# Integer image pairs in the first convolution, threshold signs, and new ends of both convolutions

## The diff under test

- First convolution: ScalarE writes the high image as 16-bit integers in one pass from PSUM, the conversion rounding; the images are kept as int16. One square pass covers both images of a pair for the first 13 pairs, for the rest only the high one. VectorE adds the low image up while it writes it.
- GpSimd makes the entries of those 13 pairs; four further entries and six half-image moments are left to VectorE. Epsilon times the count is added to the sums of squares.
- The sign of the normalised image is a comparison with one threshold per channel, mean + std * (a number made ahead of gamma and beta); the sign of gamma goes into the second weights. The low and high images are compared in one instruction each, scaled at once; the placing pass is left out. The first pair is made in two pieces of rows.
- Second convolution: five low images go by moment instructions, not three; the subtraction for pair 14 is issued between the two halves of pair 15; batch norm 2 is scale and shift from three instructions after the power.
- The gamma and beta loads come earlier; warm-up matmuls between the convolutions go from 26 and 10 to 10 and 8.

```diff
-GAP_1, GAP_2 = (26, 10), 9
-
-LOW_SUMMED = range(1, LAST - 2, 2)
+GAP_1, GAP_2 = (10, 8), 9
+
+WHOLE = PAIRS - 3
+AHEAD = 4
+SIDE_STEPS = {6: (0,), 7: (1,), 8: (2, 3), 9: (4, 5), 10: (6,), 11: (7,), 12: (8,), 13: (9,)}
+
+LOW_BN = (0, 4, 8, LAST - 2, LAST)
+LOW_SUMMED = tuple(g for g in range(PAIRS) if g not in LOW_BN)
...
+            link(g_.memset(half[:, :], 0.5))
+            link(g_.memset(per_pixel[:, 0:2], 1.0 / T))
+            link(g_.memset(per_pixel[:, 2:], 1.0 / HALF))
+            link(g_.memset(moments[:, :, 0:1], float(2 * T)))
+            link(g_.memset(moments[:, 0:2, 0:1], float(T)))
...
-            def bn_rstd(i):
+
+            def bn_power(i, exponent):
                 pool.wait_ge(s_bnvar, i + 1)
-                g_.tensor_tensor(bnv[:, i, 1:2], bnv[:, i, 0:1], neg_half[:, 0:1], ALU.pow).then_inc(s_bnrstd, 1)
-
-            bn_rstd(0)
+                g_.tensor_tensor(bnv[:, i, 1:2], bna[:, i, 1:2], exponent, ALU.pow).then_inc(s_bnrstd, 1)
+
+            pool.wait_ge(s_upper, 2 * WHOLE)
+            pool.wait_ge(s_low, 2 * WHOLE)
+            whole, total = moments[:, AHEAD:summed1, :], sums[:, 0, AHEAD:summed1]
+            link(g_.tensor_scalar(lows[:, AHEAD:], lows[:, AHEAD:], 1.0 - 1.0 / HIGH, None, ALU.mult))
+            link(g_.tensor_tensor(total, total, lows[:, AHEAD:], ALU.add))
+            link(g_.tensor_scalar(whole[:, :, 1], total, 0.5 / T, None, ALU.mult))
+            link(g_.tensor_tensor(whole[:, :, 2], whole[:, :, 1], total, ALU.mult))
+            pool.wait_ge(s_sums[0], WHOLE)
+            g_.tensor_tensor(whole[:, :, 2], sums[:, 1, AHEAD:summed1], whole[:, :, 2], ALU.subtract).then_inc(s_whole, 1)
+
+            bn_power(0, half[:, 0:1])
...
-                a_.activation(cw[:, c, 0:8 * P], src[:, 0, :].bitcast(BF16), ACT.Copy, scale=4.0)
-                a_.activation(cw[:, c, 8 * P:], src[:, 1, 0:P // 2].bitcast(BF16), ACT.Copy,
-                              scale=4.0).then_inc(s_cwok, 1)
-
-            def round_high(c, g, h0=0, h1=2):
-
-                act.wait_ge(s_conv, 2 * (c * PAIRS + g) + h1)
+                if c:
+                    act.wait_ge(s_side, 8)
+                scale = gside[:, 0:1] if c else 4.0
+                a_.activation(cw[:, c, 0:8 * P], src[:, 0, :].bitcast(BF16), ACT.Identity, scale=scale)
+                a_.activation(cw[:, c, 8 * P:], src[:, 1, 0:P // 2].bitcast(BF16), ACT.Identity,
+                              scale=scale).then_inc(s_cwok, 1)
+
+            def round_high(g, h0=0, h1=2):
+
+                act.wait_ge(s_conv, 2 * (PAIRS + g) + h1)
                 a_.activation(halves_of(rounded[:, g % 2, :])[:, h0:h1], conv_ps[g % SLOTS_A][:, h0:h1, 0:HALF],
                               ACT.Copy, scale=1.0 / HIGH, bias=ROUND_EVEN).then_inc(s_rounded, h1 - h0)
 
-            def keep_high(c, g, h0=0, h1=2, total=None):
-
-                act.wait_ge(s_rounded, 2 * (c * PAIRS + g) + h1)
+            def keep_high(g, h0=0, h1=2):
+
+                act.wait_ge(s_rounded, 2 * g + h1)
                 a_.activation(halves_of(conv1[:, 2 * g + 1, :])[:, h0:h1], halves_of(rounded[:, g % 2, :])[:, h0:h1], ACT.Copy,
-                              bias=-ROUND_EVEN, accum_out=total).then_inc(s_upper, h1 - h0)
-
-            def square_sum(v, n):
-                return a_.activation(squares, v, ACT.Square, accum_out=sums[:, 1, n:n + 1])
+                              bias=-ROUND_EVEN).then_inc(s_upper, h1 - h0)
 
             squared = [0]
 
-            def high_squares(g):
+            def high_integers(g, h0=0, h1=2):
+
+                act.wait_ge(s_conv, 2 * g + h1)
+                at = sums_1(g, h0)
+                a_.activation(halves_of(conv1i[:, 2 * g + 1, :])[:, h0:h1], conv_ps[g % SLOTS_A][:, h0:h1, 0:HALF],
+                              ACT.Copy, scale=1.0 / HIGH, accum_out=sums[:, 0, at:at + 1]).then_inc(s_upper, h1 - h0)
+
+            def squares_1(v, n, size):
+
+                k = squared[0]
+                if k > 1:
+                    act.wait_ge(s_sums[0], k - 1)
+                squared[0] += 1
+                a_.activation(squares1[:, k % 2, 0:size], v, ACT.Square, accum_out=sums[:, 1, n:n + 1]).then_inc(s_sums[0], 1)
+
+            def pair_squares(g):
+
                 act.wait_ge(s_upper, 2 * g + 2)
-                if squared[0]:
-                    act.wait_ge(s_sums[0], squared[0])
-                squared[0] += 1
-                square_sum(conv1[:, 2 * g + 1, :], g).then_inc(s_sums[0], 1)
-
-            def low_squares(g):
-
                 act.wait_ge(s_low, 2 * g + 2)
-                act.wait_ge(s_sums[0], squared[0])
-                squared[0] += 1
-                square_sum(conv1[:, 2 * g, :], sums_1(g)).then_inc(s_sums[0], 1)
+                squares_1(conv1i[:, 2 * g:2 * g + 2, :].rearrange("p a n -> p (a n)"), sums_1(g), 2 * T)
+
+            def high_squares(g, h0=0, h1=2):
+
+                act.wait_ge(s_upper, 2 * g + h1)
+                squares_1(conv1i[:, 2 * g + 1, h0 * HALF:h1 * HALF], sums_1(g, h0), (h1 - h0) * HALF)
 
             keep_weights(0, psW)
             for g in range(LAST):
-                round_high(0, g)
-                if 0 < g < LAST - 1:
-                    high_squares(g - 1)
                 if g == (IMAGES * T // 2 - 2 * P * TAPS) // T:
                     act.wait_ge(s_cwbin, 2)
-                keep_high(0, g, total=sums[:, 0, g:g + 1])
-                if g - 1 in LOW_SUMMED:
-                    low_squares(g - 1)
-            round_high(0, LAST, 0, 1)
-            keep_high(0, LAST, 0, 1, sums[:, 0, LAST:LAST + 1])
-            high_squares(LAST - 2)
-            round_high(0, LAST, 1, 2)
-            keep_high(0, LAST, 1, 2, sums[:, 0, summed1:summed1 + 1])
-            high_squares(LAST - 1)
-            high_squares(LAST)
+                high_integers(g)
+                if 0 < g <= WHOLE:
+                    pair_squares(g - 1)
+                if g >= WHOLE:
+                    high_squares(g)
+            high_integers(LAST, 0, 1)
+            high_squares(LAST, 0, 1)
+            high_integers(LAST, 1, 2)
+            high_squares(LAST, 1, 2)
...
             def low_image(g, h0=0, h1=2):
 
                 dve.wait_ge(s_upper, 2 * g + h1)
-                v_.scalar_tensor_tensor(halves_of(conv1[:, 2 * g, :])[:, h0:h1], halves_of(conv1[:, 2 * g + 1, :])[:, h0:h1], -HIGH,
+                at = sums_1(g, h0)
+                v_.scalar_tensor_tensor(halves_of(conv1i[:, 2 * g, :])[:, h0:h1], halves_of(conv1i[:, 2 * g + 1, :])[:, h0:h1], -HIGH,
                                         conv_ps[g % SLOTS_A][:, h0:h1, 0:HALF], ALU.mult, ALU.add,
-                                        accum_out=sums[:, 0, sums_1(g):sums_1(g) + 1] if g in LOW_SUMMED else None
-                                        ).then_inc(s_low, h1 - h0)
-
-            entry = [0]
+                                        accum_out=lows[:, at:at + 1]).then_inc(s_low, h1 - h0)
+
+            entry = [half_entries - 6]
...
+            def totals_1(m0, m1, share):
+
+                mark(v_.scalar_tensor_tensor(sums[:, 0, m0:m1], lows[:, m0:m1], share, sums[:, 0, m0:m1], ALU.mult, ALU.add))
+
+            def means(m0, m1, pixels):
+
+                marked()
+                t, total = triples(m0, m1)
+                if pixels:
+                    mark(v_.tensor_scalar(t[:, :, 1], total, 1.0 / pixels, None, ALU.mult))
+                else:
+                    mark(v_.tensor_tensor(t[:, :, 1], total, per_pixel[:, m0:m1], ALU.mult))
+
+            def centres(m0, m1):
+
+                marked()
+                t, total = triples(m0, m1)
+                mark(v_.tensor_tensor(t[:, :, 2], t[:, :, 1], total, ALU.mult))
+
+            def spreads(i, m0, m1, squared):
+
+                dve.wait_ge(s_sums[i], squared)
+                marked()
+                t, _ = triples(m0, m1)
+                mark(v_.scalar_tensor_tensor(t[:, :, 2], sums[:, 1, m0:m1], EPS * IMAGES * T / (m1 - m0), t[:, :, 2],
+                                             ALU.add, ALU.subtract))
...
+            def gamma_side(k):
+
+                gamma, beta, gamma2 = bnp[:, 0:1], bnp[:, 1:2], bnp[:, 2:3]
+                if k == 0:
+                    dve.wait_ge(s_bnp, 64)
+                    v_.tensor_scalar(gside[:, 0:1], gamma, 0.0, 0.5, ALU.is_ge, ALU.subtract).then_inc(s_side, 1)
...
+                if k == 8:
+                    dve.wait_ge(s_side, 7)
+                    v_.tensor_tensor(gside[:, 5:6], gside[:, 4:5], gside[:, 3:4], ALU.subtract).then_inc(s_side, 1)
+                if k == 9:
+                    v_.tensor_scalar(gside[:, 6:7], gamma2, -1.0, None, ALU.mult).then_inc(s_side, 1)
...
+            def aggregate(i, entries):
+
+                marked()
+                v_.bn_aggr(bna[:, i, :], entries).then_inc(s_bnvar, 1)
+                dve.wait_ge(s_bnrstd, i + 1)
+
             for g in range(LAST):
                 if g == LATE_W2 + 2:
                     sign_w(1)
```

(224 more changed lines are left out.)

9 lines of the change are left out of this document (4 added, 5 removed).

## What the kernel has to compute

```python
def binarize(x):
    return jnp.where(x >= 0, 1.0, -1.0).astype(x.dtype)

def batchnorm_train(x, gamma, beta):
    mean = jnp.mean(x, axis=(0, 2, 3), keepdims=True)
    var = jnp.mean(jnp.square(x - mean), axis=(0, 2, 3), keepdims=True)
    xn = (x - mean) * jax.lax.rsqrt(var + EPS)
    return xn * gamma[None, :, None, None] + beta[None, :, None, None]

residual = x                                   # (32, 128, 28, 28)
out = conv3x3(binarize(x), binarize(w1))
out = batchnorm_train(out, gamma1, beta1)
out = jnp.clip(out, -1.0, 1.0)
out = conv3x3(binarize(out), binarize(w2))
out = out + residual
out = batchnorm_train(out, gamma2, beta2)
out = jnp.clip(out, -1.0, 1.0)
t = _to_tokens(out)                            # (32, 784, 128)
t = t + attention(layer_norm(t))               # band of 32
t = t + moe(layer_norm(t))                     # 8 experts, top 2
```

## Baseline

| what | value |
|---|---|
| time before, median of 3 runs | 281.94 us (281.83 to 282.13) |
| profiled execution: its time / span of its slowest core | 283.85 us / 282.1 us |
| spans of the cores | 276.4 to 282.1 us, mean granted clock 0.992 to 1.000 |
| busy over the span | PE 252.2, DVE 243.6, ACT 208.4, POOL 56.1 us |
| 28 to 36 us (first convolution) | of 8.00 us: PE busy 8.00, DVE 7.89, ACT 7.80 |
| 84 to 96 us (second convolution) | of 12.00 us: PE busy 12.00, DVE 11.91, ACT 11.97 |
| 60 to 66 us (between them) | PE busy 6.00 (warm-up matmuls), DVE 4.62, ACT 4.51 |
| 66 to 72 us | PE busy 4.54, DVE 5.23, ACT 0.60 |

### Profiler output for the unedited kernel

The page is one execution under the profiler, slowest core; times in us unless marked ns, Lnnn a source line. Parts: engine busy times, 40 slices in busy tenths (PEclk is TensorE's granted clock), DMA queues, the critical chain, the costliest instruction groups (busy, mean ns, idle before and its releaser), DMA issues.

```text
span 282.1 us, 5088 instructions; the slowest of 8 cores (276.4 to 282.1 us)
## 1 busy us (share of the span) xinstructions
PE 252.2 (89%) x1681; PEld 150.8 (53%) x1681; DVE 243.6 (86%) x610; ACT 208.4 (74%) x386; POOL 56.1 (20%) x76
## 2 busy tenths in 40 slices
PE   5799999997999999978876677799995999999995
PEld 2455555564666555646621433466663766666552
DVE  1489999998899999979899999898885789999784
ACT  1259999891589999998598589769754576867761
POOL 7000000005000000004855665321151030110000
PEclk9999999999999999999999999999998899999999
DMA  6999999300000000000000000062466527165360
GB/s 159 301 329 318 334 321 311 79 3 0 0 2 2 0 2 0 0 5 0 3 0 0 2 0 0 5 228 67 166 48 210 174 88 249 66 203 173 146 230 28
DMA packets 12202, 30.00 MB, mean 106 GB/s; under 512 B 2216, under 2 KB 6032, under 8 KB 12176
## 3 DMA queue, kind: packets, MB, share of 16 engines
q1 hardware_dynamic: 12176, 29.69, 33.8%
HBM read 27.98 MB, written 1.71 MB: 105 GB/s over the span
## 4 chain that ended last, share of the span: by engine, by line
PE 37%; DVE 27%; ACT 15%; issue 11%; DMA 8%; POOL 1%; SPq 0%; DVEq 0%; ACTq 0%; POOLq 0%
PE psX L1559 9%; ACT arena L857 6%; DMA arena<-in_x_dram 4%; DVE arena L969 3%; DMA arena<-token_weights 3%; ACT arena L755 3%; PE psW L1348 3%; DVE arena L1079 3%; PE psA L1348 2%; PE psF L1348 2%; DVE arena L1066 2%; DVE arena L1087 2%; DVE arena L959 2%; PE psA L1534 2%; DVE arena L960 2%
## 5 line engine op out<-in xcount | busy, mean ns | idle before, releaser
L755 ACT ACTIVATE arena<-arena 128x784 bf16<-128x784 f32 (+1 forms) x51 | 43.2, 847 | 0.3
L1287 DVE TENSOR_TENSOR arena<-arena 128x392 f32<-128x392 f32 x64 | 35.2, 578 | 3.2 <-DMA arena<-token_weights 2.7
L1559 PE MATMUL psX<-arena,w2f 128*128 128x392 f32 x92 | 36.5, 494 | 0.2 <-DVE arena L1287 0.2
L751 ACT ACTIVATE arena<-arena 128x784 f16<-128x784 f32 (+1 forms) x34 | 27.5, 810 | 0.4
L1348 PE MATMUL psA<-arena 128*128 128x392 f16 (+2 forms) x144 | 24.8, 325 | 2.5 <-DVE arena L969 2.0
L1348 PE MATMUL psW<-arena 128*128 128x392 f16 (+2 forms) x144 | 24.7, 325 | 1.5 <-DVE arena L969 1.5
L857 ACT ACTIVATE arena<-arena,bh 128x1568 f32<-128x1568 f32 x16 | 24.5, 1592 | 1.6 <-DVE arena L529 1.6
L1348 PE MATMUL psX<-arena 128*128 128x392 f16 (+2 forms) x144 | 24.7, 325 | 0.4 <-DVE arena L969 0.4
L1348 PE MATMUL psF<-arena 128*128 128x392 f16 (+2 forms) x144 | 24.7, 325 | 0.0
L671 POOL TENSOR_TENSOR bnv<-bnv,neg_half 128x1 f32<-128x1 f32 x2 | 1.2, 577 | 113.8 <-DVE bnv L1042 113.8
L927 ACT ACTIVATE arena<-psA,rwT 128x392 f32<-128x392 f32 x32 | 18.6, 580 | 5.1 <-PE psA L1536 5.1
(11 more groups left out here) (228 smaller groups left out, 606.7 us busy)
## 6 DMA issues: line engine op xcount, KB each, us to landing
arena<-token_weights SPq DMA_DIRECT2D x16, 784.0 KB, 6.6
arena<-in_x_dram SPq DMA_DIRECT2D x15, 784.0 KB, 18.7
out_dram<-arena SPq DMA_DIRECT2D x7, 196.0 KB, 6.7
arena<-in_L_conv_w_dram SPq DMA_DIRECT2D x2, 576.0 KB, 11.5
w1f<-in_L_ffn_w_dram SPq DMA_DIRECT2D x1, 512.0 KB, 16.7
w2f<-in_L_ffn_w_dram SPq DMA_DIRECT2D x1, 512.0 KB, 17.2
arena<-in_x_dram SPq DMA_DIRECT2D x1, 420.0 KB, 7.0
arena<-in_x_dram SPq DMA_DIRECT2D x1, 364.0 KB, 8.8
```

Of the source, the lines that this page charges most:

```text
L751: a_.activation(halves_of(conv1[:, 2 * g + 1, :])[:, h0:h1], halves_of(rounded[:, g % 2, :])[:, h0:h1], ACT.Copy, bias=-ROUND_EVEN, accum_ ...
L755: return a_.activation(squares, v, ACT.Square, accum_out=sums[:, 1, n:n + 1])
L1287: v_.tensor_tensor(weighed[:, v % WEIGHED_RING, :], hidden[:, v % HIDDEN_RING, :], spread[:, b % SPREAD_RING, j * HALF:(j + 1) * HALF], AL ...
L1559: mm(acc[:, 0:HALF], w2f[:, j, :], weighed[:, v % WEIGHED_RING, :], start=False, stop=(j == EXPERTS - 1)).then_inc(s_down, 1)
```

## Timing with the edit

Change in run time: -0.57%.

The ratio of the changed kernel to the one before is 0.9943, 95% interval 0.9915 to 0.9970, which on 281.75 us (median before in these comparisons) is 280.1 us. This ratio, like those further down, leaves out executions more than 1.5% longer than the shortest of the same kernel, here 12 of 20 (282.28 to 315.82 us), though most of these have one to three late cores, as the profiled one has. The plain median of all 20 executions is 283.05 us (277.59 to 315.82), against 281.75 us before, so by that measure the kernel became 1.3 us slower. Both numbers are needed: the change can be faster (277.59 us at best, before 280.88), and in 12 of 20 executions isn't. The profiled execution took 281.23 us.

A forecast was written before the change was run, and what follows sets the result against it. The prediction took TensorE to bound both convolutions, with most gain from the serial hand-over between them. Its terms, 0.4 + 0.1 + 2.3 - 0.1 = 2.7 us off 281.94, gave about 279.3 us, range 278.0 to 281.3.

The forecast's parts named there:

- The hand-over: Serial chain from the first convolution's last low half to the second's first matmul: shorter by 2.3 us in sum.
- last low half and moments up to the aggregation: Between the convolutions: one ScalarE pass in place of two for the high image brings the last low half forward about 0.5 us.
- aggregation and epsilon: Between the convolutions: aggregation over 87 numbers, not 186, falls from 0.99 to 0.55 us; the epsilon addition (0.2) goes.
- one instruction less behind the power: Between the convolutions: of the two affine instructions one stays, a gain of 0.25 us.
- signs and packing of the first pair: Start of the second convolution: signs done for the upper rows first take 1.1 us, 0.9 less.
- First convolution: TensorE loses short waits for the packing beside VectorE's two low-image moment passes; these passes go, gaining 0.4 us.
- The rest of the second convolution and its end: TensorE keeps its rate, 0.1 us gained; at the end rounding slips 0.3, dropped epsilon returns 0.2, so 0.1 lost.
- The warm-ups: Between the convolutions: fewer warm-up matmuls leave TensorE idle for under 2 us, expected to do no harm.
- The feared way to a slower kernel: Second convolution: slow 16-bit integer comparisons make VectorE the bound by 0.4 us per pair, about 285 us; slower 0.09.

## Looking back

### Why the prediction was right in range, and where it missed

It forecast 279.3 us (278.0 to 281.3) from 281.94, 2.7 us less; measured is a ratio of 0.9943, about 280.1 us, 1.6 us less. The range holds that time, but by luck in part: two errors of opposite sign stand behind it, a hand-over that gained more than forecast and small loads whose effect the sum left out. The plain median of all 20 executions, 283.05 us, lies outside the range.

**The main cause of the outcome.** A hand-over between the convolutions shortened by 2.8 us on every core (11.75 to 8.95 us from the start of the last pair to the first matmul of the second convolution) makes the kernel faster, and four small parameter loads, moved into the stream of x, take a large part back on the core that sets the time, by the plain median more than all of it. With the loads back in their old place and all else of the change kept, the kernel took 277.65 us (4 executions), ratio 0.9816 (0.9739 to 0.9892), not 0.9943. With the loads alone moved in the kernel before it took 285.10 us as plain median against 281.84, ratio 1.0049 (0.9996 to 1.0102), and TensorE waited for x on six of eight cores.

**The step that failed: the loads weren't priced at all.** The prediction took the first convolution as bound by TensorE and had no term for the move of the four parameter loads. These loads of 0.5 KB hold the issue queue for 6.1 us (11.34 to 17.45 on core 7), and the x loads behind them are issued 3.8 to 6.2 us later than before, core by core. Core 7's load of pair 8 is issued at 18.62, lands 17.9 us later, and VectorE has waited 5.28 us for it by then. TensorE's standstill of 3.24 us is followed by 18 matmuls that ran in part at 1.2 GHz, 4.77 us in place of 3.08. The moment at which batch norm 2 is first applied shows the sum of hand-over and loads, one profiled execution each, as the mean over the cores and for cores 5 and 7:

| kernel | mean | core 5 | core 7 |
|---|---|---|---|
| before | 126.78 us | 127.56 | 126.13 |
| loads alone moved | 128.81 | 128.47 | 129.65 |
| the change | 124.71 | 128.25 | 128.74 |
| the change, loads back | 123.70 | 124.13 | 124.08 |

In the changed kernel the loads cost 1.0 us on the mean core, but 4.1 and 4.7 on the two that end last. In the kernel before they cost 2.0 us on the mean core, and 5.1 on core 2, the last one there (131.67 us, before 126.58). The Trainium skill, page "DMA: Bandwidth & Descriptors", section "Bandwidth", says that transfers under 64 KB are dominated by their descriptors rather than their bytes. The trace agrees that bytes say little, with 2 KB in all and a queue held for 6.1 us; but as three of the same loads held it for 0.43 or 0.44 us each at their old place, where they stand counts for more than their descriptors.

**The hand-over: right as the source of the gain, with one term too small and one put down to the wrong reason.** It was to gain 2.3 us and gained 2.79 (core 7 after against core 5 before).

| term | predicted | measured |
|---|---|---|
| last low half and moments up to the aggregation | 0.5 | 0.96 |
| aggregation and epsilon | 0.64 | 0.70 |
| one instruction less behind the power | 0.25 | 0.28 |
| signs and packing of the first pair | 0.9 | 0.85 |

The first term is the mis-sized one. Counted from the start of the last pair, the last low half came 1.11 us earlier (4.04 us, before 5.15), where one ScalarE pass in place of two was priced at 0.5; the moments behind it took 0.15 longer. The aggregation over 87 numbers took 0.55 us, as estimated. The last term came out in size and not in reason: it was put down to doing the upper rows first. With the first pair made whole, the first matmul came only 0.33 us later and the second pair 0.1 us. The other 0.5 us is by the traces the placing pass, which the threshold comparison makes needless (0.47 us at 66.90 before); that part wasn't tested by itself. What the pieces win at the first matmul is nearly given back: from the first pair to the second TensorE takes 3.18 us (63.20 to 66.38, core 0 with the loads back), with the first pair whole 2.91. The second pair is late because one of its comparisons takes 1.18 us, as the last section shows.

**First convolution: right.** 0.4 us forecast. Before, TensorE waited 0.49 or 0.50 us for the packing at 46 to 48 us on all eight cores; with the loads back there is no such wait, and the last pair starts at 55.31 us on the mean core, before at 55.66.

**The rest of the second convolution and its end: nearly right.** From its first matmul to its last pair 48.98 us became 48.85. From there to the batch norm 10.38 became 10.60, as the subtraction placed between the halves waits for ScalarE:

```profile
119.66 0.85 ACT L786 ACTIVATE arena<-arena 128x784 f16<-128x784 f32 x1
...
120.56 0.50 PE L1446 MATMUL psF<-arena,minus_high 128*128 128x392 f16 x2 [0.79 <-ACT arena L786]
...
122.56 0.50 ACT L780 ACTIVATE arena<-psX 128x392 f32<-128x392 f32 x1 [0.27 <-PE psX L1437]
```

Forecast was 0.1 lost here, measured 0.22: the rounding of the last half slipped by 0.37 us against the start of the last pair, where 0.3 was forecast, and one instruction less around the power gave 0.18 back. This loss was read from the two traces; the order alone was not undone.

**The warm-ups: right, and worth more than thought.** Fewer of them did no harm to the clock, which stayed at 1.00 over the hand-over on all cores, though TensorE stood idle for 1.6 us in it (1.02 and 0.59, core 7). With the loads in their old place and 26 and 10 warm-ups put back the kernel took 280.15 us, 2.5 us more than with 10 and 8: 1.07 us by their number alone, the rest, as the profile suggests, by a late constant load ahead of them and a lower clock on some cores.

**The feared way to a slower kernel** (16-bit integers compared at half the speed) didn't come. Two comparisons of 784 integers take 0.8 us (0.39 and 0.42 on core 7, at 72.4 us), where one of 1568 16-bit floats took 0.71 before. The Trainium skill, page "VectorE: DVE Perf Modes", section "What auto-detection actually checks", makes the fast modes for 16-bit data depend on every tensor being 16-bit with a step of 1 or -1; the trace agrees, as the integers go nearly as fast as the floats.

**What stays open.** The terms of the hand-over and the first convolution give 3.1 us on the mean core (126.78 to 123.70), the time with the loads back fell by 4.2 by the medians (281.84 to 277.65), 5.2 by the ratio. In the profiled executions the part from batch norm 2 to the end took 151.7 us on the mean core before and 150.8 after, but also 150.8 in the kernel before with the loads moved, whose code there is the same; so it varies between executions, and how much of the last microsecond is real isn't settled. What the loads cost the kernel is 3.6 us by the two ratios (0.9943 and 0.9816, on 281.8) and 5.4 by the plain medians (283.05 and 277.65). The four executions behind 277.65 and 0.9816 are few: with the loads back and the first pair made whole, five of ten took 279.48 to 281.76 us. Why only some cores lose much is known one step back. On core 2 the load of pair 8 was issued later still, at 19.17, but landed after 14.2 us, and TensorE lost 0.43; on core 7 it took 17.9. Why the landing differs isn't shown. The dip in the transfers isn't it: over 24 to 28 us core 0 fell to 211 GB/s and lost 1.09 us, core 7 to 226 and lost 3.24.

### What to carry to other kernels

Price every load that moves, however small, by the queue that it stands in: what matters is which large load is issued behind it, and whether that one has time to spare. In a program on many cores read all of them: here the mean core lost 1.0 us to the loads and the slowest over 4, not the same cores each time, and a standstill of TensorE can be paid twice, as itself and as the slow clock behind it. When the chain between two matmul stages is shortened, cut the warm-up matmuls with it, or they become the chain.

### What the runs showed of the hardware that was not expected

- The four 0.5 KB loads held the issue queue for 3.32, 0.44, 0.43 and 0.43 us where they stood behind the last large load (46.46 to 51.2 us before, core 5), and for 2.48, 1.77, 0.78 and 0.91 us with large ones before and behind them (11.34 to 17.4 us after, core 7). The load on the transfers alone doesn't explain it: they ran at 316 GB/s over 48 to 50 us before.
- TensorE waits of 0.43 to 1.09 us in the first convolution after the change left the granted clock at 1.00 (cores 0, 2 and 4); those of 2.39 and 3.24 us were followed by 0.71 and 0.72 over 40 to 44 us. Length alone doesn't decide it: in the kernel before with the loads moved, a wait of 3.83 us (core 2) lowered the clock to 0.74 over 36 to 40 us and 0.84 over 40 to 44, and one of 3.75 us (core 4), longer than the 2.39, left it at 1.00.
- The comparison of 784 integers that takes 0.42 us took 1.18 at 64.54 us on core 0 with the loads back, while GpSimd prepared the expert biases (its instructions at 64.47 and 64.89). The comparison took 1.18 us on all eight cores, after the change as with the loads back, and in the kernel before one placing pass took 1.07 us beside the same GpSimd work, in place of 0.36. After the change it lies on the way to the second pair, which then starts 0.26 us late; moving that GpSimd work wasn't tried:

```profile
64.47 0.45 POOL L711 TENSOR_TENSOR b2hl<-b2low,b2f 24x128 f16<-24x128 f32 x1
64.54 1.18 DVE L1149 TENSOR_SCALAR arena<-arena,bnv 128x784 f16<-128x784 int16 x1
64.89 0.60 POOL L712 TENSOR_TENSOR edges<-edges,ba_t 112x256 f32<-112x256 f32 x1
```
